# A fused attention and FFN layer on eight cores: where the first key tile's scores go, two key loads, the last maxima's placing, and the order of the head

## The chip, the cores and the metric

One Trainium2 chip, eight cores. Each core computes 256 of the 2048 tokens (core c has tokens c, c+8, c+16, ...), and keys and values of all tokens for itself; the cores don't talk to each other. The time of a run is the device time of the slowest core, in microseconds.

## What is computed

One layer on 2048 tokens of width 512, 16 heads of 32, in float32:

```python
q, k, v = (split_heads(x @ ternary(w).T) for w in (w_q, w_k, w_v))   # ternary: per group of 128, scale * {-1, 0, 1}
q, k = rope(q), rope(k)
probs = softmax(where(causal, -inf, q @ k.T * 32 ** -0.5))
x = layernorm(x + merge_heads(probs @ v) @ ternary(w_o).T)
x = layernorm(x + ((silu(x @ w_gate * s_gate) * (x @ w_up * s_up)) @ w_down) * s_down)
```

## The kernel before

Two programs follow each other on each core, each a block in which every engine has its own list of instructions, ordered by semaphores; all engines meet at the end of a block.

**The projections** (`project_program`, 0 to about 152 us). A product with float32 accuracy is made of three: each operand is split into a rounded high part and the low rest. So every weight tile n (0 to 3 of w_v, 4 to 7 of w_k, 8 to 11 of w_q) runs through a chain: load (SP), magnitude and sign (`magnitude_and_sign`, ACT L528, L529), mean magnitude by a product with a constant matrix (`mean_magnitudes`, PE L410, plain float32, two passes), scale and mask (`scale_and_mask`, DVE L644, L646), quantise (POOL L326), high part (`high_weights`, ACT L533), low part (`low_weights`, DVE L652). Token tiles have a high part (`high_tokens`, ACT L544) and a low part, by DVE (L657) for blocks 0 and 3 and by POOL (L335) for the others, there in between its `quantise` calls. PE computes the products in the order of `PRODUCTS` (`part`, L425): four tiles of values of token block 0, one step of 12 products for each of the four weight tiles; then values of block 1, keys of block 0, the queries, keys 1, values 2, keys 2, keys 3, values 3. Keys and queries are rotated on DVE (L667, L677, L687) and POOL (L354), rounded by ACT (L566, L572) and split by POOL (L368); SP stores the keys (L254, L256). From the values of block 2 on, scores for the running maxima of the softmax are computed between the products (`max_unit`, L468, L473): 48 units in two slots of PSUM, so a unit waits until the one before last is taken. DVE takes each (`take_max`): for the first key tile of a head group it copies (L695, four units: 0, 1, 8 and 9), for later ones it takes the larger (L699). At the end the maxima are turned (L484), negated (L706), turned back (L492) and placed in `q_stack`, by ACT for three head groups (L605) and by DVE for the last (L746). Six idle products (L520) end PE's list. SP ends with waits for the key stores (L313, L314) and the loads of key blocks 4 and 5 (`load_keys`, L113), which go into memory that the last value products read.

**Attention and FFN** (`attention_and_ffn_program`). For 64 steps e (four head groups of 16 key tiles) PE makes scores (L981, L986), ACT the exponential (L1205), DVE the sum (L1267, L1270), PE the value products (L1011). SP loads the remaining key blocks in the order of `LOADS`, each into one of six slots. Then come the output projection and the FFN (from L1055 on).

Of the kernel before, what the change touches and what calls it, by code (L numbers as in the profile page):

```python
# [68 lines left out]
NM = len(MAXIMA)  # L69

# [46 lines left out]
def project_program(nc, x_t, xq_t, w_t, rope, rope_q, hidden, parts, q_parts, v_all, q_hi, q_lo, tail_rows, mask, ident16,  # L117
# [8 lines left out]
    with ExitStack() as ctx:  # L126
# [43 lines left out]
        hi_stored, lo_stored = [sem(f"hi_stored{g}") for g in range(G)], [sem(f"lo_stored{g}") for g in range(G)]  # L170
        max_ready, max_taken, max_turned = sem("max_ready"), sem("max_taken"), sem("max_turned")
# [29 lines left out]
        def slot(m):  # L201
            return 4 + 2 * (m % 2)

# [16 lines left out]
        with nc.Block() as block:  # L220
            @block.sync
            def _(sp):
# [47 lines left out]
                sp.dma_start(hidden_t[:], hidden).then_inc(hidden_loaded, 16)  # L270
                for half in range(2):
                    load_x(2, half)
                load_w(8)
                load_w(9)
                load_rope(0)
                load_rope(1)
                for n in range(10, NW):
                    load_w(n)
# [37 lines left out]
                sp.wait_ge(prod_ready, NUMBER["v", 3, TB - 1] + 1)  # L316
                load_keys(sp, 4, parts, k_slots, k_loaded)
                load_keys(sp, 5, parts, k_slots, k_loaded)
# [85 lines left out]
            def _(pe):  # L404
# [7 lines left out]

                def part(product, k):
# [39 lines left out]
                def max_unit(m):  # L453
# [9 lines left out]
                    at_least(pe, max_taken, m - 1)  # L463
# [12 lines left out]
                def turn_maxima(g):  # L476
                    m = NM + g

                    pe.wait_ge(max_taken, NM)
# [22 lines left out]
                for n in range(KC):  # L502
                    mean_magnitudes(n)
                for k in range(KC):

                    pe.wait_ge(w_lo_done, k + 1)
                    wait_low_tokens(pe, 0, k)
                    for t in range(TB):
                        last = part(("v", 0, t), k)
                        if k == KC - 1:  # L510
                            last.then_inc(prod_ready, 1)
                    mean_magnitudes(KC + k)
# [4 lines left out]
                turn_back(3)  # L517
# [5 lines left out]
            def _(act):  # L523
# [49 lines left out]

                def place_queries(heads):
# [8 lines left out]
                for n in range(KC):  # L583
                    magnitude_and_sign(n)
                high_tokens(0, [0, 1])
                for n in range(NW):
                    if n:
                        if n + KC - 1 < NW:
                            magnitude_and_sign(n + KC - 1)
                    high_weights(n)  # L590
                    if n == 0:
                        high_tokens(0, [2, 3])
                    if n in (1, 2):
                        high_tokens(1, range(2 * n - 2, 2 * n))
                    if n == 4:
                        for t in range(TB):
                            copy_values(0, t)
# [14 lines left out]
                for product in PRODUCTS[2 * TB:]:  # L612
                    kind, b, i = product
                    u = TURN.get(product)
                    if kind == "v":
                        copy_values(b, i)
# [22 lines left out]
            def _(dve):  # L639
# [50 lines left out]
                def take_max(m):  # L690
                    j, gs = MAXIMA[m]
                    here, there = unit_view(m)
                    dve.wait_ge(max_ready, m + 1)
                    if j == 0:
                        nc.vector.tensor_copy(there, here).then_inc(max_taken, 1)  # L695
                    else:

                        dve.wait_ge(max_taken, UNIT[j - 1, gs[-1]] + 1)
                        nc.vector.tensor_tensor(there, here, there, ALU.max).then_inc(max_taken, 1)  # L699
# [14 lines left out]
                for n in range(NW + 1):  # L714
                    if n < NW:
                        scale_and_mask(n)
                    if 1 <= n <= KC:

                        low_tokens(0, n - 1)
                    if n:  # L720
                        low_weights(n - 1)
                    if n == 9:
# [19 lines left out]
                for g in range(G):  # L742
                    negate_maxima(g)

                dve.wait_ge(max_back, G)
                nc.vector.tensor_copy(q_stack[MROW:P, :, G - 1, :],  # L746
                                      ps[MROW:P, slot(NM + G - 1), 0:TQ].unsqueeze(1).to_broadcast([P - MROW, HG, TQ]))
# [763 lines left out]
```

## Time and profile before

| | us |
|---|---|
| three runs: median (lowest to highest) | 296.0 (294.14 to 296.73) |
| the profiled execution | 294.47 |
| span of its slowest core, 2 | 292.7 |
| spans of the others | 288.2 to 291.7 |

| engine, core 2 | busy us | share | instructions |
|---|---|---|---|
| PE | 267.3 | 91% | 2017 |
| PE weight load | 210.2 | 72% | 2017 |
| DVE | 210.0 | 72% | 312 |
| ACT | 141.4 | 48% | 239 |
| POOL | 125.1 | 43% | 118 |

The busy share is a mean over stages with different limits; which wait ends last is read in each stage. A span goes from the first to the last instruction of the program on a core; the run's own time is some 1.8 us longer than the slowest span.

### The profile page before, as it was taken

The page shows a single profiled execution, that of the slowest core. Times are in us where ns is not written, and L with a number is a line of the kernel's source. Part 1 is how long each engine was busy: PE and PEld are TensorE (multiplying, and loading weights), DVE is VectorE, ACT ScalarE, POOL GpSimd, SP SyncE. Part 2 cuts the span into 40 slices and gives each one's busy share as a digit, 9 for nine tenths or more (in the row PEclk, how much of TensorE's full clock was granted, in tenths as well). Part 3 has the DMA queues.
Part 4 walks back from the last instruction along what each step waited for, and adds up shares of the span by engine and source line. Part 5 has one row for each costly group of instructions (what it writes and reads, how often), then busy time and mean ns, then how long its engine had stood idle before and what let it go on. Part 6 is the DMA issues. An engine that isn't in the chain of part 4 may idle for free. (4 is left out here: it accounts for less than half of the span.)

```text
span 292.7 us, 5361 instructions; the slowest of 8 cores (288.2 to 292.7 us)
## 1 busy us (share of the span) xinstructions
PE 267.3 (91%) x2017; PEld 210.2 (72%) x2017; DVE 210.0 (72%) x312; ACT 141.4 (48%) x239; POOL 125.1 (43%) x118
## 2 busy tenths in 40 slices
PE   0789999989899999999979999999999999999990
PEld 0267677878567777778857677778786877999970
DVE  0499468969999899885457889899999754631135
ACT  1886583157222223186527557676675546333320
POOL 2379377699653358899000232040211014433224
PEclk9999999999999999999996999999999999999997
DMA  5963724177299942559999999999800000000001
GB/s 76 300 235 76 212 74 144 72 295 281 43 371 214 247 130 112 202 175 248 274 294 239 266 258 228 245 241 242 188 5 2 1 2 1 2 0 0 3 0 72
DMA packets 15002, 44.42 MB, mean 152 GB/s; under 512 B 1952, under 2 KB 2464, under 8 KB 13216
## 3 DMA queue, kind: packets, MB, share of 16 engines
q1 hardware_dynamic: 14976, 44.07, 55.3%
q8 instruction: 16, 0.26, 0.4%
q14 instruction: 10, 0.08, 0.1%
HBM read 29.38 MB, written 14.68 MB: 151 GB/s over the span
## 5 line engine op out<-in xcount | busy, mean ns | idle before, releaser
L1270 DVE TENSOR_TENSOR at_acc<-at_probs,at_acc 128x960 f32<-128x960 f32 (+14 forms) x60 | 49.5, 825 | 4.5 <-ACT at_probs L1205 0.2
L1205 ACT ACTIVATE at_probs<-ps 128x1024 f32<-128x1024 f32 (+7 forms) x64 | 38.4, 624 | 26.0 <-PE ps L986 21.6
L699 DVE TENSOR_TENSOR pj_run_max<-ps,pj_run_max 128x896 f32<-128x896 f32 (+11 forms) x44 | 38.7, 883 | 8.2 <-PE ps L473 6.3
L425 PE MATMUL ps<-wv_hi,xt_hi 128*128 128x512 f32 x64 | 30.1, 470 | 2.1 <-DVE wv_lo L652 2.1
L354 POOL TENSOR_TENSOR pj_rotated<-pj_rotated,pj_turned 128x512 f32<-128x512 f32 (+1 forms) x20 | 24.7, 1233 | 9.7 <-DVE pj_turned L687 9.3
L425 PE MATMUL ps<-xt_hi,wk_hi 128*128 128x512 f32 x64 | 27.6, 431 | 0.8 <-issue 0.8
L955 POOL TENSOR_TENSOR wv_lo<-v_all,wv_lo 128x256 fp32r<-128x256 f32 x15 | 14.3, 951 | 32.1 <-ACT wv_lo L1254 32.1
L1410 DVE SCALAR_TENSOR_TENSOR v_all<-ps,s_gu,v_all 128x256 f32<-128x256 f32 x15 | 7.3, 484 | 27.4 <-PE ps L1100 25.8
L468 PE MATMUL ps<-pj_q_diag,pj_k_hi 128*128 128x256 f32 (+8 forms) x96 | 24.8, 341 | 1.2 <-DVE pj_run_max L695 1.2
L326 POOL TENSOR_TENSOR v_all<-v_all,pj_run_max 128x512 f32<-128x512 f32 x12 | 17.3, 1439 | 19.5 <-DVE v_all L646 19.4
L572 ACT ACTIVATE pj_k_hi<-pj_rotated 128x512 fp32r<-128x512 f32 x16 | 10.1, 632 | 31.4 <-POOL pj_rotated L354 31.4
L425 PE MATMUL ps<-wv_lo,xt_hi 128*128 128x512 f32 x64 | 25.1, 393 | 0.0
L425 PE MATMUL ps<-xt_hi,wk_lo 128*128 128x512 f32 x64 | 25.1, 393 | 0.0
L425 PE MATMUL ps<-wv_hi,xt_lo 128*128 128x512 f32 x64 | 25.1, 392 | 0.0
L425 PE MATMUL ps<-xt_lo,wk_hi 128*128 128x512 f32 x64 | 25.0, 390 | 0.0
L916 POOL TENSOR_TENSOR at_w_abs<-at_w_abs,at_w_sign 128x512 f32<-128x512 f32 x4 | 5.6, 1395 | 42.6 <-DVE at_w_abs L1277 42.6
L1011 PE MATMUL ps<-at_probs,v_all 128*32 128x256 f32 (+15 forms) x512 | 23.2, 300 | 0.3 <-ACT at_probs L1205 0.3
L468 PEld LDWEIGHTS ps<-pj_q_diag,pj_k_hi 128*128 128x128 f32 x96 | 17.6, 188 | 5.8 <-DVE pj_run_max L695 1.6
L410 PE MATMUL ps<-v_all,mean_of 128*128 128x512 f32 x24 | 13.5, 670 | 8.8 <-ACT v_all L528 8.7
L368 POOL TENSOR_TENSOR pj_k_lo<-pj_rotated,pj_k_hi 128x512 fp32r<-128x512 f32 x16 | 21.0, 1320 | 0.0
L552 ACT ACTIVATE v_all<-ps 128x512 f32<-128x512 f32 x16 | 9.4, 591 | 20.8 <-PE ps L425 20.4
L1011 PEld LDWEIGHTS ps<-at_probs,v_all 128*32 128x32 f32 x512 | 11.9, 112 | 6.4 <-ACT at_probs L1205 3.7
(167 smaller groups left out, 617.2 us busy)
## 6 DMA issues: line engine op xcount, KB each, us to landing
parts<-pj_k_hi SPq DMA_DIRECT2D x32, 256.0 KB, 6.6
parts<-pj_k_lo SPq DMA_DIRECT2D x16, 256.0 KB, 6.3
xt_hi<-parts SPq DMA_DIRECT2D x5, 768.0 KB, 10.6
xt_lo<-parts SPq DMA_DIRECT2D x5, 768.0 KB, 10.8
v_all<-w_t SPq DMA_DIRECT2D x12, 256.0 KB, 7.5
x_raw<-x_t SPq DMA_DIRECT2D x6, 512.0 KB, 5.7
w_i<-w_ffn SPq DMA_DIRECT2D x4, 768.0 KB, 13.6
wk_lo<-parts SPq DMA_DIRECT2D x3, 768.0 KB, 13.0
```

What stands on the lines that cost most here:

```text
L326: nc.gpsimd.tensor_tensor(w_abs[:, n % 4, :], w_abs[:, n % 4, :], w_sign[:, n % 4, :], ALU.mult).then_inc(quant_done, 1)
L354: nc.gpsimd.tensor_tensor(rotated[:, u % 3, 0:w], rotated[:, u % 3, 0:w], turned[:, u % 2, 0:w], ALU.add).then_inc(rope_done, 1)
L368: nc.gpsimd.tensor_tensor(to, rotated[:, u % 3, 0:w], hi.bitcast(F32), ALU.subtract).then_inc(split_lo, 1)
L410: nc.tensor.matmul(ps[:, 4 + n % 4, :], mean_of[:], w_abs[:, n % 4, :], start=True, stop=True).then_inc(mean_ready, 1)
L425: last = nc.tensor.matmul(to, lhs, rhs, start=(k == 0 and n == 0), stop=(k == KC - 1 and n == 2))
L468: nc.tensor.matmul(to, k_hi[:, (b % 2) * G + g, (j % TB) * P:(j % TB + 1) * P], q_diag[:, h:h + heads, g, TQ - made:], start=True, stop=False)
L572: nc.scalar.activation(k_hi[:, (b % 2) * G + g, :], rotated[:, u % 3, :], ACT.Copy).then_inc(split_hi, 1)
L699: nc.vector.tensor_tensor(there, here, there, ALU.max).then_inc(max_taken, 1)
L955: nc.gpsimd.tensor_tensor(fuse_lo[:, o % 2, :], fuse[:, o % 2, :], fuse_hi[:, o % 2, :].bitcast(F32), ALU.subtract).then_inc(fuse_lo_done, 1)
L1011: last = nc.tensor.matmul(ps_y[rows, to, 0, seen(e)], v_all[:, j, g * P + h * HD:g * P + (h + 1) * HD], probs[:, e % PR, h, seen(e)], star ...
L1205: nc.scalar.activation(to, here[:, :, :, seen(e)], ACT.Exp, scale=SCALE).then_inc(exp_done, 1)
L1270: nc.vector.tensor_tensor(a, p, a, ALU.add).then_inc(added, 1)
```

## The change

1. **First key tile.** A list `FIRST_TILE` of the four units of key tile 0. ACT copies them into the running maxima (`begin_maxima`, semaphore `max_begun`), just ahead of its copies of the values; DVE passes them over. Waits for taken units count both semaphores (`wait_taken`).
2. **Two key loads and the last maxima.** Key blocks 4 and 5 are loaded at the start of the attention block, first in `LOADS`, no longer at the end of the projections. The placing of the last head group's maxima moves to the head of DVE's list in the attention block; PE's first value product waits for it (`maxima_placed`), since both use the same PSUM bank.
3. **The head.** PE multiplies two constant matrices 16 times ahead of the first mean product and 8 times after the second; the fourth mean product moves behind the first step of value products. ACT's order of magnitudes, token tiles and high parts changes, and with it the loads of weight tiles 8 to 11, which go ahead of query tokens and rotation tables. DVE makes the first low part of weights ahead of that of the tokens.

```diff
+FIRST_TILE = [m for m, (j, _) in enumerate(MAXIMA) if j == 0]
+        def wait_taken(eng, count):
+            begun = sum(m < count for m in FIRST_TILE)
+            at_least(eng, max_begun, begun)
+            at_least(eng, max_taken, count - begun)
 # SP
                 sp.dma_start(hidden_t[:], hidden).then_inc(hidden_loaded, 16)
+                load_w(8)
+                load_w(9)
                 for half in range(2):
                     load_x(2, half)
-                load_w(8)
-                load_w(9)
+                for n in range(10, NW):
+                    load_w(n)
                 load_rope(0)
                 load_rope(1)
-                for n in range(10, NW):
-                    load_w(n)
...
-                sp.wait_ge(prod_ready, NUMBER["v", 3, TB - 1] + 1)
-                load_keys(sp, 4, parts, k_slots, k_loaded)
-                load_keys(sp, 5, parts, k_slots, k_loaded)
 # PE
+                def warm_up(count):
+                    for _ in range(count):
+                        nc.tensor.matmul(ps[:, 0, 0:P], mean_of[:], ones[:], start=True, stop=True)
-                    at_least(pe, max_taken, m - 1)
+                    wait_taken(pe, m - 1)
-                for n in range(KC):
-                    mean_magnitudes(n)
+                warm_up(16)
+                mean_magnitudes(0)
+                mean_magnitudes(1)
+                warm_up(8)
+                mean_magnitudes(2)
                 for k in range(KC):
...
+                    if k == 0:
+                        mean_magnitudes(KC - 1)
                     mean_magnitudes(KC + k)
 # ACT
+                def begin_maxima(m):
+                    here, there = unit_view(m)
+                    act.wait_ge(max_ready, m + 1)
+                    act.wait_ge(sin_done, TURN["q", 0, G - 1] + 1)
+                    nc.scalar.activation(there, here, ACT.Copy).then_inc(max_begun, 1)
-                for n in range(KC):
-                    magnitude_and_sign(n)
-                high_tokens(0, [0, 1])
-                for n in range(NW):
-                    if n:
-                        if n + KC - 1 < NW:
-                            magnitude_and_sign(n + KC - 1)
+                magnitude_and_sign(0)
+                magnitude_and_sign(1)
+                high_tokens(0, [0])
+                high_weights(0)
+                magnitude_and_sign(2)
+                high_tokens(0, [1])
+                high_weights(1)
+                magnitude_and_sign(3)
+                high_tokens(0, [2])
+                magnitude_and_sign(4)
+                for n in range(2, NW):
+                    if n + KC - 1 < NW:
+                        magnitude_and_sign(n + KC - 1)
                     high_weights(n)
-                    if n == 0:
-                        high_tokens(0, [2, 3])
-                    if n in (1, 2):
-                        high_tokens(1, range(2 * n - 2, 2 * n))
+                    if n == 2:
+                        high_tokens(0, [3])
+                        high_tokens(1, [0])
+                    if n == 3:
+                        high_tokens(1, [1, 2])
                     if n == 4:
+                        high_tokens(1, [3])
                         for t in range(TB):
                             copy_values(0, t)
...
                     if kind == "v":
+                        for m in spans[product]:
+                            if m in FIRST_TILE:
+                                begin_maxima(m)
                         copy_values(b, i)
 # DVE
                 def take_max(m):
+                    if m in FIRST_TILE:
+                        return
                     dve.wait_ge(max_ready, m + 1)
-                    if j == 0:
-                        nc.vector.tensor_copy(there, here).then_inc(max_taken, 1)
-                    else:
-                        dve.wait_ge(max_taken, UNIT[j - 1, gs[-1]] + 1)
-                        nc.vector.tensor_tensor(there, here, there, ALU.max).then_inc(max_taken, 1)
+                    wait_taken(dve, UNIT[j - 1, gs[-1]] + 1)
+                    nc.vector.tensor_tensor(there, here, there, ALU.max).then_inc(max_taken, 1)
...
-                    if 1 <= n <= KC:
+                    if 2 <= n <= KC:
                         low_tokens(0, n - 1)
                     if n:
                         low_weights(n - 1)
+                    if n == 1:
+                        low_tokens(0, 0)
...
-                dve.wait_ge(max_back, G)
-                nc.vector.tensor_copy(q_stack[MROW:P, :, G - 1, :],
-                                      ps[MROW:P, slot(NM + G - 1), 0:TQ].unsqueeze(1).to_broadcast([P - MROW, HG, TQ]))
 # the attention block: SP, PE, DVE
-LOADS = [("keys", 6), ("ffn", 0), ("keys", 7), ("ffn", 1), ("keys", 9), ("keys", 8), ("keys", 10), ("keys", 11),
+LOADS = [("keys", 4), ("keys", 5), ("keys", 6), ("ffn", 0), ("keys", 7), ("ffn", 1), ("keys", 9), ("keys", 8), ("keys", 10), ("keys", 11),
...
                     pe.wait_ge(exp_done, e + 1)
+                    if e == 0:
+                        pe.wait_ge(maxima_placed, 1)
...
+                nc.vector.tensor_copy(q_stack[MROW:P, :, G - 1, :],
+                                      last_maxima.unsqueeze(1).to_broadcast([P - MROW, HG, TQ])).then_inc(maxima_placed, 1)
                 for e in range(NE):
                     add(e)
```

## Rows read from the trace of the kernel before

**Rows 1.** Spans of the cores: us, mean granted TensorE clock.
```profile
core 0: 291.7 us, clock 0.982
...
core 2: 292.7 us, clock 0.981
core 3: 288.2 us, clock 0.995
...
core 5: 291.7 us, clock 0.989
```

**Rows 2.** Waits of PE, core 2, 16 to 150: us in total, times, longest.
```profile
PE ps L425 <- issue: 1.2, 2, 0.8
```

**Rows 3.** Timeline of core 2: start, us, engine, line, out<-in, count [idle before <-releaser].
```profile
8.67 5.26 PE L410 MATMUL ps<-v_all,mean_of 128*128 128x512 f32 x8 [8.67 <-ACT v_all L528]
...
10.75 0.69 DVE L644 SCALAR_TENSOR_TENSOR pj_run_max<-ps,pj_run_max 128x512 f32<-128x512 f32 x1 [8.58 <-PE ps L410]
...
12.20 1.28 POOL L326 TENSOR_TENSOR v_all<-v_all,pj_run_max 128x512 f32<-128x512 f32 x1 [9.36 <-DVE v_all L646]
...
13.01 1.13 ACT L544 ACTIVATE xt_hi<-x_raw 128x512 fp32r<-128x512 f32 x2
...
14.05 0.61 ACT L533 ACTIVATE wv_hi<-v_all 128x512 fp32r<-128x512 f32 x1
...
14.69 1.33 DVE L652 TENSOR_TENSOR wv_lo<-v_all,wv_hi 128x512 fp32r<-128x512 f32 x1 [0.35 <-ACT wv_hi L533]
...
16.08 0.53 PE L425 MATMUL ps<-wv_hi,xt_hi 128*128 128x512 f32 x1 [2.15 <-DVE wv_lo L652]
...
18.99 1.02 PE L410 MATMUL ps<-v_all,mean_of 128*128 128x512 f32 x2
...
19.62 0.63 ACT L528 ACTIVATE v_all<-v_all 128x512 f32<-128x512 f32 x1 [0.78 <-DVE wv_lo L652]
...
20.87 1.61 POOL L326 TENSOR_TENSOR v_all<-v_all,pj_run_max 128x512 f32<-128x512 f32 x1 [0.19 <-DVE v_all L646]
```

**Rows 4.** Timeline of core 2, weight loads 8 and 9 and rotations' wait.
```profile
25.86 0.87 SPq L228 DMA_DIRECT2D v_all<-w_t  x2
...
33.01 0.63 ACT L528 ACTIVATE v_all<-v_all 128x512 f32<-128x512 f32 x1 [2.41 <-DMA v_all<-w_t]
...
63.60 0.47 PE L425 MATMUL ps<-xt_hi,wk_hi 128*128 128x512 f32 x1 [0.83 <-issue]
```

**Rows 5.** Timeline of core 2 at the first key tile; last row: group of exponentials.
```profile
78.00 2.34 DVE L695 COPY pj_run_max<-ps 128x1024 f32<-128x1024 f32 x2
...
79.26 0.69 PE L468 MATMUL ps<-pj_q_diag,pj_k_hi 128*128 128x480 f32 x2 [1.17 <-DVE pj_run_max L695]
...
80.85 0.60 ACT L552 ACTIVATE v_all<-ps 128x512 f32<-128x512 f32 x1 [3.87 <-PE ps L425]
...
L1205 ACT ACTIVATE at_probs<-ps 128x1024 f32<-128x1024 f32 x4 | 4.1, 1025 | 6.3 <-PE ps L986 6.3
```

**Rows 6.** Timeline of core 2 at the block's end; last row: a wait of SP.
```profile
150.12 1.64 PE L520 MATMUL ps<-pj_k_hi 128*128 128x512 f32 x6
...
150.41 1.23 DVE L746 CAST q_stack<-ps 32x1024 fp32r<-32x1024 f32 x1 [0.53 <-PE ps L492]
...
152.01 0.30 SPq L113 DMA_DIRECT2D xt_hi<-parts  x1
152.37 0.42 SPq L113 DMA_DIRECT2D xt_lo<-parts  x1
...
153.38 0.71 PE L981 MATMUL ps<-q_stack,xt_hi 100*128 100x256 f32 x4 [1.62 <-PEq L220]
...
SPq L314 <- DMA parts<-pj_k_lo: 0.6, 1, 0.6
```

**Rows 7.** Attention's start on core 3; stretches, clock third from the end: cores 2, 0.
```profile
150.68 0.71 PE L981 MATMUL ps<-q_stack,xt_hi 100*128 100x256 f32 x4 [0.45 <-PEq L220]
...
153.00:160.00 7.00, 6.62 (x48) 5.07 (x49) 4.42 (x5) 4.43 (x6) 0.10 (x1) 0.66 1.02 239
...
16.00:20.00 4.00, 3.27 (x7) 1.79 (x6) 3.50 (x6) 4.00 (x9) 0.89 (x1) 0.50 0.90 297
```

More of the change, by code:

```diff
@@ L170, in project_program @@
         hi_stored, lo_stored = [sem(f"hi_stored{g}") for g in range(G)], [sem(f"lo_stored{g}") for g in range(G)]
+        max_begun = sem("max_begun")
         max_ready, max_taken, max_turned = sem("max_ready"), sem("max_taken"), sem("max_turned")
@@ L477, in turn_maxima @@
                     m = NM + g
-                    pe.wait_ge(max_taken, NM)
+                    wait_taken(pe, NM)
                     at_least(pe, max_placed, g - 1)
@@ L516, in _ @@
                         mean_magnitudes(2 * KC + product[2])
-                turn_back(3)
+                assert slot(NM + G - 1) == 2 * S3
+                turn_back(G - 1)
                 for _ in range(6):
@@ L769 @@
 SG = 3
-LOADS = [("keys", 6), ("ffn", 0), ("keys", 7), ("ffn", 1), ("keys", 9), ("keys", 8), ("keys", 10), ("keys", 11),
+LOADS = [("keys", 4), ("keys", 5), ("keys", 6), ("ffn", 0), ("keys", 7), ("ffn", 1), ("keys", 9), ("keys", 8), ("keys", 10), ("keys", 11),
          ("keys", 12), ("ffn", 2), ("keys", 13), ("ffn", 3), ("keys", 14), ("keys", 15)]
-assert sorted(n for what, n in LOADS if what == "keys") == list(range(NS, G * NB))
+assert sorted(n for what, n in LOADS if what == "keys") == list(range(NB, G * NB))
 def attention_and_ffn_program(nc, out, parts, scales, s_down, w_ffn, x_own, v_all, tail_rows, mask, ident16, ones, mean_of,
@@ L832, in attention_and_ffn_program @@
         y_early, halves_added = sb("y_early", [P, P], F32), sem("halves_added")
+        maxima_placed = sem("maxima_placed")
+        last_maxima = ps_all[MROW:P, 2 * S3, 0:TQ]
         moved, moved_out = sb("moved", [P, 2, TQ], F32), sem("moved_out")
@@ L895, in _ @@
                     if what == "keys":
-                        was = max(t for t in range(n) if slot_of(t) == slot_of(n))
-                        sp.wait_ge(scores_ready, NJ * (was // NB) + LAST_USE[was % NB] + 1)
+                        was = max((t for t in range(n) if slot_of(t) == slot_of(n)), default=None)
+                        if was is not None:
+                            sp.wait_ge(scores_ready, NJ * (was // NB) + LAST_USE[was % NB] + 1)
                         load_keys(sp, n, parts, k_slots, k_loaded)
```

## The prediction

> **What bounds the kernel now.** I read the spans of the cores first [rows 1]: the slowest, core 2, takes 292.7 us, the fastest, core 3, 288.2, so the time is that of one late core and a gain counts only as far as the next-latest cores share it. Next came TensorE's waits from the first projection product (16 us) to the last (150 us): on core 2 the two gaps of together 1.2 us that the view calls "issue" [rows 2], the 1.17 us of [rows 5], and hardly another. TensorE is the bound there; whatever shortens its queue or closes a gap moves what follows. Then I read four places in the timeline. In the head [rows 3] the first product, at 16.08, is the end of a chain: magnitude on ACT, mean on PE (L410), scale on DVE (L644), quantise on POOL (L326), round on ACT (L533), low part on DVE (L652). In [rows 4] ACT stands 2.41 us for a weight load (issued 25.86, used 33.01); the low parts, and then the rotations on DVE and POOL, come that much later, and the two gaps of [rows 2], at 61 and 63.6, are PE waiting for a bank that the rotations free. In [rows 5] PE waits for DVE's copies of the first key tile. In [rows 6] PE is done with the block at 151.76 (150.12 + 1.64) and starts attention at 153.38. Last, the clock [rows 7]: it is granted at 1.00, or at 0.50 (2.4 and 1.2 GHz) for a few microseconds after PE has idled.
>
> **Part 1, the head.** The four mean products, eight passes, start at 8.67; from the first one's start to DVE's start are 2.08 us, while a later one's two passes take 1.02 [rows 3]. So the first runs at the low clock, though the record shows none. If the 16 warm-up products have raised it by then, DVE starts 1.05 us earlier, at 9.70; POOL's 1.28 us then end at 12.43. Before the change ACT rounds two token tiles at 13.01 and comes to the weight tile at 14.05; in the new order it has one token tile behind it and waits, so this rounding runs at 12.45. DVE's low part takes 1.33 as now, to 14.4; the token tile's low part, now behind it, 0.69 as DVE's other 128x512 pieces. First product: 15.1, a gain of 1.0 (bounds: 0 if the clock isn't up and ACT's order brings nothing, 1.6 if DVE's two parts were free).
>
> The fourth mean product, so far done in the wait before 16.08, now stands in PE's queue behind the first step: about +0.9, going by the two passes of 1.02 at 18.99, where a step of 12 products (16.08 to 18.99) is followed by its own mean product. From there PE works without a gap, about 3.6 us a step, so the 1.0 is given back: the net is about 0.
>
> The Trainium skill says of this clock (TensorE: Matmul & The Clock Gate, Part 1) that half rate is the default and activity releases it. By that rule the warm-up products do what this sum takes them to do; without them the first product would stand at 16.1 and the net would be +0.9. The rows on the first and the later mean products agree with it; the same rule carries the last rival.
>
> Against it stands a new wait: POOL runs `low_tokens(1, ...)` in between its `quantise` calls, and ACT now rounds those token tiles behind `high_weights(2)` and `high_weights(3)`, not beside `high_weights(1)`. POOL's `quantise(3)` queues behind that. Worked forward in ACT's pieces of 0.61 to 0.63: the magnitude pair of weight tile 5 stands at 19.62 and comes at best 0.4 sooner, to 20.4; the rounding of weight tile 2 ends at 21.0, the last token tile of block 0 at 21.6, tile 0 of block 1 at 22.2. POOL needs some 1.5 for its low part, so `quantise(3)` starts near 23.7 instead of 20.87 and ends at 25.0; rounding 0.61 and low part 0.69 bring 26.4. PE, with steps of 3.6, stands at this fourth step at 15.1 + 0.9 + 3 x 3.6 = 26.8. So the wait is covered by 0.4 us; without the cover (a low part of 1.33 instead of 0.69, say) it costs up to 0.9, and ACT's copies of the values, which come behind it, up to 0.5 more.
>
> **Part 2, the load order.** Weight tiles 8 and 9 are issued at 25.86 because the query tokens' load waits ahead of them for DVE; 10 and 11 stand behind the rotation tables, which wait for POOL. Both go ahead. The moved tables wait only for what is then done, and the query tokens follow two short issues, so nothing behind is late. ACT's 2.41 us go, but ACT gets there later by what POOL's order costs (between the 0.9 above and the 2.8 by which `quantise(3)` is late; I put it at 1.7). I take the rest, 0.7, off the chain that ends in the rotations; PE's wait there falls from 1.2 to 0.5. Head and loads together: -0.7 (bounds +1.0, POOL's order uncovered; -1.4, all of the wait and a bit of the head).
>
> **Part 3, the first key tile.** DVE copies the first two units at 78.00 (2.34 us for two); PE waits 1.17 for its bank, to 79.26, so it wanted to go on at 78.09 [rows 5]. ACT is idle for 3.87 before 80.85, that is from 76.98. The trace has no ACT copy of this shape; the nearest is the exponential, 128x1024 out of PSUM in 1025 ns; I take it, with 2.34/2 = 1.17 of DVE as the upper bound. The scores of the first unit are there by 77, since PE was to go on to the third at 78.09; so ACT's first copy runs from 77.0 to 78.05 and PE's gap falls from 1.17 to about 0.1: -1.0 (bounds -1.17, and -0.5 if ACT is held up by as much). Of the other two first-tile units no wait of PE stands in the view, so they bring nothing. DVE loses 4 x 1.17 us, which frees no one else.
>
> **Part 4, the end of the block.** All engines meet there. SP comes last: it waits for the last key store (L314), issues two key loads at 152.01 and 152.37 (0.30 and 0.42) and lets the others go near 153.0 [rows 6]. Without the loads SP is there near 152.0, PE at 151.76: attention begins near 152.5, -0.85. If the stores don't come earlier with the earlier products, this stays and part of 2 and 3 is lost; the stores are issued by ACT's and POOL's results, so they should. On core 3, where SP was ready before PE, PE waited only 0.45 us [rows 7] and nothing is to be had: bounds 0 and -0.97. DVE's 1.23 us of placing goes into the attention block, where DVE's first sum and PE's first value product wait for the first exponential anyway, which takes 1.03 [rows 5] and stands behind the first scores. Free; uncovered it would cost 1.2 once. The two loads now stand first in the next block, 0.3 us after it begins; their keys are those of the second head group, first used after the 16 key tiles of the first. Free as well; were they late, PE would stand there for what is missing.
>
> **Part 5, the clock behind the gap.** On core 2 the clock is at 0.66 over 153 to 160; from its first attention product to the end it takes 292.7 - 153.38 = 139.3 us, core 3, whose wait was 0.45, 288.2 - 150.68 = 137.5. The half-clock stretch costs 1.8. With a wait of some 0.8 instead of 1.62 I expect it to go more often than not.
>
> **The sum.** Core 2: -0.7 - 1.0 - 0.85 = -2.55, with the clock -4.35: 290.15 or 288.35. Core 5 (291.7), by the same terms: 289.1. Core 0 (291.7), with a head at half clock [rows 7], I count without part 2's gain and with 0.6, somewhat over half of the bound, at the block's end: 290.1, or less if that stretch goes. The slowest of eight thus stands near 289.5, -3.2 against 292.7. The profiled execution took 294.47, 1.77 more than its slowest span; it becomes 291.3. The three runs have a median of 296.0, 1.5 above the profiled one, as if some core was later still; 296.0 - 3.2 = 292.8.
>
> **Rivals.** (a) The forecast: 292.8, own range 291 to 294. Chance 0.55. (b) The stalls go, the half clock after the block's end stays on a late core: core 2 at 290.15, so 293.5. For it: attention's start keeps PE waiting for exponentials anyway. Against: core 3 kept its clock. 0.22. (c) The head loses what the loads give: head and loads from 0 to +1.0 (POOL's order uncovered), the maxima at -0.5 to -1.0, the end at -0.85: -0.35 to -1.85, so 294.2 to 295.7. For it: the cover is 0.4 us, and the low parts on DVE vary between 0.69 and 1.33. 0.15. (d) Slower: the new head leaves PE pauses between the warm-up products, the first mean product and the first step, and the clock falls into the projection. Core 0 shows it: half clock over all of 16 to 20 [rows 7], 2.0 us lost in those four. The Trainium skill's page named above makes half rate the state that follows idleness, which is this mechanism. Core 2 loses 0.34 x 7 = 2.4 in the 7 us at attention's start, so a stretch in the head may lose 2 to 3.4 if it goes on as long: 296.0 + 3.4 + 0.9 - 1.85 = 298.5 on a core that is already the latest; it decides from about 3 us of loss. Against: core 2 idled 2.15 us before 16.08 and kept full clock. 0.08.
>
> **How the numbers follow.** About 1% (3 us) is what a measurement of this kernel can tell from no change. Faster by over 1% is under 293.0: most of (a), 0.50. Slower by over 1% is the upper end of (d), 0.05. Within: 0.45. For the range the best case, core 5 with 1.4 + 1.17 + 0.97 gone, gives 288.2 and 291.5 by the median; with a run's own spread (294.1 to 296.7) the low end is 290.2, and (c) whole with a part of (d) the high end, 296.4.
>
> **What would show it.** Right: first product near 15.1, but the second step still near 19.6; no wait of ACT for a weight load near 33; PE's wait at the rotations under 0.6; no gap over 0.2 at the first key tile; PE's wait before attention under 1.0 on all cores; clock at 1.00 there. Wrong: a gap at the fourth weight step or at the first product of the second token block (POOL's order), a clock of 0.50 inside 8 to 20 on more than one core, or stores that hold SP as late as before.

## The result, and the profile after

Median of six runs 291.26 us (290.73 to 291.95); the kernel before, six runs beside it, 296.1. The ratio is 0.985, with an interval of 0.982 to 0.989 (the two medians alone give 0.984). The profiled execution took 290.73, its slowest span 288.9 (core 7), against 294.47 and 292.7. Times and ratios here and below, each ratio to the kernel before on the same chip, leave out executions in which some cores were disturbed; two profiles (the head alone, and the change without warm-up) have one such core in the attention block, and of them only the heads and the waits before attention are read.

The stages, each from the first row of its kind in a core's timeline, as a mean of the eight cores:

| stage, us | before | after | |
|---|---|---|---|
| start to the first magnitude (the first load) | 7.49 | 7.59 | +0.10 |
| to the first product | 8.58 | 7.09 | -1.49 |
| to the first key product | 28.82 | 29.96 | +1.14 |
| to the first unit of maxima | 29.90 | 29.56 | -0.34 |
| to the end of the last product | 74.01 | 72.66 | -1.35 |
| maxima turned back, idle products | 2.46 | 2.46 | 0 |
| PE's wait before attention | 1.34 | 0.58 | -0.76 |
| attention and output projection, to the first FFN product (below: attention) | 82.96 | 82.74 | -0.22 |
| the rest | 55.08 | 55.08 | 0 |
| span | 290.64 | 287.73 | -2.91 |

From the first magnitude to the first unit this is -0.68 in the mean, but the cores differ: -0.3 to -2.8 on cores 0, 2, 4, 5 and 6, while 1, 3 and 7 take longer than before, by 0.6, 0.1 and 1.3. Core 7 is now the slowest. Part of the mean is core 0's half clock in the head before [rows 7]. The six profiles that have the old head and the old loads show means of 66.7 to 68.1 us here, so that half a microsecond in this stretch says little.

Spans of the cores after; the latest is now within 2.3 us of the earliest, where [rows 1] have 4.5:

```profile
core 2: 286.8 us, clock 0.990
...
core 5: 286.6 us, clock 0.995
...
core 7: 288.9 us, clock 0.994
```

The head of core 2 in the timeline, against [rows 3]:

```profile
6.41 0.63 ACT L544 ACTIVATE v_all<-v_all 128x512 f32<-128x512 f32 x1 [4.40 <-DMA v_all<-w_t]
...
7.10 2.17 PE L415 MATMUL ps<-v_all,mean_of 128*128 128x512 f32 x4 [0.42 <-ACT v_all L544]
...
8.26 0.69 DVE L678 SCALAR_TENSOR_TENSOR pj_run_max<-ps,pj_run_max 128x512 f32<-128x512 f32 x1 [6.08 <-PE ps L415]
...
11.68 1.08 DVE L686 TENSOR_TENSOR wv_lo<-v_all,wv_hi 128x512 fp32r<-128x512 f32 x1 [0.93 <-ACT wv_hi L549]
...
13.51 0.47 PE L435 MATMUL ps<-wv_hi,xt_hi 128*128 128x512 f32 x1 [0.17 <-DVE xt_lo L691]
...
20.13 0.62 ACT L560 ACTIVATE xt_hi<-pj_rope_t 128x512 fp32r<-128x512 f32 x1
...
20.83 1.28 POOL L340 TENSOR_TENSOR xt_lo<-pj_rope_t,xt_hi 128x512 fp32r<-128x512 f32 x1 [4.40 <-ACT xt_hi L560]
...
20.84 1.02 PE L415 MATMUL ps<-v_all,mean_of 128*128 128x512 f32 x2
...
21.29 0.79 PE L435 MATMUL ps<-wv_hi,xt_hi 128*128 128x512 f32 x1
...
22.06 1.75 POOL L331 TENSOR_TENSOR v_all<-v_all,pj_run_max 128x512 f32<-128x512 f32 x1
...
23.84 0.63 ACT L549 ACTIVATE wv_hi<-v_all 128x512 fp32r<-128x512 f32 x1 [2.05 <-POOL v_all L331]
...
24.43 1.02 PE L415 MATMUL ps<-v_all,mean_of 128*128 128x512 f32 x2
...
25.25 0.50 PE L435 MATMUL ps<-wv_hi,xt_hi 128*128 128x512 f32 x1
```

From the first mean product to DVE it takes 1.16 us, where it took 2.08. But POOL stands 4.40 us for the token tile that ACT rounds at 20.13, and its fourth `quantise` (22.06) comes 8.55 behind the first product instead of 4.79; ACT stands 2.05 for that. The third step of products starts 0.45 behind its mean product (20.84, 21.29), the fourth 0.82 (24.43, 25.25): PE is 0.37 late there.

PE's waits on core 2 (in total, times, longest), and from the timeline the rotations' wait, against [rows 2, 4]:

```profile
PE ps L435 <- issue: 0.8, 1, 0.8
...
PE ps L435 <- ACT v_all L568: 0.2, 1, 0.2
PE ps L435 <- POOL xt_lo L340: 0.2, 1, 0.2
```

```profile
61.30 0.42 DVE L711 TENSOR_TENSOR pj_rotated<-ps,pj_run_max 128x256 f32<-128x256 f32 x1 [1.18 <-POOL pj_k_lo L373]
...
61.82 0.47 PE L435 MATMUL ps<-xt_hi,wk_hi 128*128 128x512 f32 x1 [0.84 <-issue]
```

The first key tile, against [rows 5], and the block's end on core 2, against [rows 6]:

```profile
75.08 1.92 ACT L595 ACTIVATE pj_run_max<-ps 128x1024 f32<-128x1024 f32 x2
...
76.14 0.70 PE L478 MATMUL ps<-pj_q_diag,pj_k_hi 128*128 128x480 f32 x2
...
148.86 0.30 SPq L114 DMA_DIRECT2D xt_hi<-parts  x1
148.89 1.23 DVE L1390 CAST q_stack<-ps 32x1024 fp32r<-32x1024 f32 x1 [2.19 <-PEq L228]
...
149.04 0.71 PE L1016 MATMUL ps<-q_stack,xt_hi 100*128 100x256 f32 x4 [0.45 <-PEq L228]
...
149.85 1.03 ACT L1243 ACTIVATE at_probs<-ps 128x1024 f32<-128x1024 f32 x1 [2.04 <-PE ps L1021]
```

PE's third unit starts at 76.14 without a wait. The two ACT rows overlap; one copy takes 1.018 us, by the group of the four:

```profile
L595 ACT ACTIVATE pj_run_max<-ps 128x1024 f32<-128x1024 f32 x4 | 4.0, 1018 | 1.5 <-PE ps L483 1.5
```

At the block's end the placing on DVE (148.89 to 150.12) lies beside the first exponential. PE waits 0.45. On core 7 it waits 1.23: ACT ends there at 149.15, the idle products at 149.93, the next block begins at 150.97, and what is left in between is SP's wait for the stores (total, times, longest):

```profile
SPq L322 <- DMA parts<-pj_k_lo: 6.8, 2, 6.5
```

### The profile page after: what moved, and what is told of

Read it like the earlier page. It is cut to its first block and busy times, and to the rows that moved or that the text cites. A ratio compares the mean times of both kernels' runs of the same rounds, so it can differ in the third digit from the quotient of the medians.

```text
span 288.9 us, 5499 instructions; the slowest of 8 cores (286.6 to 288.9 us)
## 1 busy us (share of the span) xinstructions
PE 271.4 (94%) x2065; PEld 215.3 (75%) x2065; DVE 204.1 (71%) x308; ACT 145.1 (50%) x243; POOL 123.3 (43%) x118
## 3 DMA queue, kind: packets, MB, share of 16 engines
HBM read 29.38 MB, written 14.68 MB: 153 GB/s over the span
## 5 line engine op out<-in xcount | busy, mean ns | idle before, releaser
L588 ACT ACTIVATE pj_k_hi<-pj_rotated 128x512 fp32r<-128x512 f32 x16 | 10.1, 632 | 30.5 <-POOL pj_rotated L359 30.4
L1049 PE MATMUL ps<-at_probs,v_all 128*32 128x256 f32 (+15 forms) x512 | 21.8, 286 | 0.3 <-ACT at_probs L1243 0.3
L435 PEld LDWEIGHTS ps<-wv_hi,xt_hi 128*128 128x128 f32 x64 | 12.0, 188 | 5.6 <-DVE wv_lo L686 1.5
L1049 PEld LDWEIGHTS ps<-at_probs,v_all 128*32 128x32 f32 x512 | 11.4, 109 | 6.1 <-ACT at_probs L1243 3.9
```

The costliest lines, as they stand in the source:

```text
L435: last = nc.tensor.matmul(to, lhs, rhs, start=(k == 0 and n == 0), stop=(k == KC - 1 and n == 2))
L1049: last = nc.tensor.matmul(ps_y[rows, to, 0, seen(e)], v_all[:, j, g * P + h * HD:g * P + (h + 1) * HD], probs[:, e % PR, h, seen(e)], star ...
```

## The experiments

**The first key tile alone.** The kernel before, with only this:

```diff
+                        for m in spans[product]:
+                            if m in FIRST_TILE:
+                                begin_maxima(m)
                         copy_values(b, i)
```

> The kernel before with the first part alone: ACT copies the four first-tile units, DVE passes them over. My theory (the parts add up, and PE's queue is the bound there): PE's gap at the first key tile, 1.17 us on every core before, falls under 0.2, and the stretch from the first unit's scores to the last projection product shrinks from 74.0 by 1.3 us on every core, as it did with the whole change (72.66); the wait before attention and the clock behind it stay as before. Time: 1.0 to 1.4 us under the kernel before. Rival (the head carries the whole gain): the stretch shrinks, but SP's wait for the key stores doesn't move, so attention begins when it did: 0 to -0.4 us.

Measured: ratio 1.000 (0.996 to 1.004). From the first unit to the last product 72.66 on all cores instead of 74.01, the whole gain; then PE waits 1.9 to 3.6 us on five cores, and all five have half clock behind it. Core 4 in the timeline, and its windows (last columns: granted clock, DMA share, GB/s):

```profile
148.70 1.64 PE L528 MATMUL ps<-pj_k_hi 128*128 128x512 f32 x6
...
151.76 0.30 SPq L114 DMA_DIRECT2D xt_hi<-parts  x1
152.12 1.21 SPq L114 DMA_DIRECT2D xt_lo<-parts  x1
...
153.93 1.19 PE L998 MATMUL ps<-q_stack,xt_hi 100*128 100x256 f32 x4 [3.58 <-PEq L228]
```

```profile
156.00:159.00 3.00, 3.00 (x24) 2.51 (x26) 2.23 (x3) 2.56 (x4) 0.00 (x0) 0.50 1.03 232
```

PE is done at 150.34; SP comes to its two loads at 151.76 and needs until 153.33 to issue them. On such cores what PE gains before the end of the block is lost while SP holds it. The stretch shrank as the theory had it, and the time did not, as the rival had it.

**The two loads and the placing alone.**

```diff
-                load_keys(sp, 4, parts, k_slots, k_loaded)
-                load_keys(sp, 5, parts, k_slots, k_loaded)
...
-                dve.wait_ge(max_back, G)
-                nc.vector.tensor_copy(q_stack[MROW:P, :, G - 1, :],
...
+                    if e == 0:
+                        pe.wait_ge(maxima_placed, 1)
```

> The kernel before with the second part alone: the loads of key blocks 4 and 5 and the last head group's placing move to the attention block. My theory: the wait of PE before attention falls from 0.5 to 2.1 us to 0.45 to 1.2 on all cores, and with it the half clock at attention's start goes (before on four of eight cores, 1.75 us each where it lasts 6.8 us): from the first attention product to the first FFN product 82.5 to 82.8 us on all cores, and 1.5 to 2.6 us under the kernel before. Rival (attention's start, not the wait, drops the clock): the wait shrinks, but two or more cores still take 84.2 us there, and the time falls by 0.4 to 0.9 only.

Measured: 0.995 (0.992 to 0.999). The wait is 0.45 to 0.92 on all cores, with no half clock recorded behind it; the attention block takes 82.48 on six of them, so the loads and the placing cost nothing there (cores 3 and 5 are below, under the hardware).

**The two together**, the head as before:

> The kernel before with ACT's copies of the first key tile and with the two key loads and the placing moved; the head as before. Theory (alone, the first key tile's gain ends in the wait for the stores and the two loads behind them, which is why it alone gave nothing): from unit 0 to the last product 72.66 instead of 74.0, wait before attention 0.45 to 1.3 on all cores instead of 1.9 to 3.6, no half clock, attention 82.75; so 1.34 + 0.3 to 1.2 less than before on each core and the sum is larger than the sum of the two alone: ratio 0.990. Rival (the two parts only add): the ratio of the two key loads alone, 0.995. Second rival (the stores themselves are late when the products end sooner): waits of 1.5 and more stay on most cores, with half clock behind them.

Measured: 0.992 (0.987 to 0.997). 72.65 to the last product, and the wait 0.45 to 0.49 on seven cores and 0.92 on the eighth. The tile's 1.35 us now arrives: the second part is its condition. The stages show it; the ratios' intervals overlap and do not.

**The head alone**, with the load order:

> The kernel before with the third part alone: warm-up products, ACT's and DVE's order, the load order of weight tiles 8 to 11. My theory: the first product comes 1.0 to 2.5 us earlier, near 14.7, but the fourth mean product (0.9) and POOL's late quantising give it back, so the first key product stands near 44.6 as before; the rotations' wait falls to 0.8; the clock drops behind the projections stay. Time: 0 to 0.8 us under the kernel before. Rival (the head carries the gain): 2 us or more under it, with the first key product 1.5 us earlier or more.

Measured: 0.995 (0.991 to 1.000). First magnitude to first product 7.09 on six cores (7.17 in the mean), to the first unit 66.69, the same as in the whole change (66.62; before 67.30). The ratio's interval takes in the theory's 0 to 0.8 us and the rival's 2; the first key product, at 44.2 in the mean, speaks for the theory.

**The change without the 24 warm-up products.**

```diff
-                warm_up(16)
-                warm_up(8)
```

> The changed kernel without its 24 warm-up products. My theory: the first mean product runs at the low clock again, its scale comes some 0.9 us later, the first product near 15.6, and everything behind it follows: 0.5 to 1.2 us slower than the changed kernel. Rival (ACT's and POOL's chain, not PE's clock, sets the first 45 us): the first product comes later but the first key product stays within 0.3 us: the same time as the changed kernel.

Measured: 0.994 (0.990 to 0.998). DVE starts 2.86 behind the first magnitude on every core, as before the change, instead of 1.85; the first product stands at 8.48 instead of 7.09 behind it, and half clock lies in the head of five cores. Core 1, windows (granted clock third from the end):

```profile
14.00:16.00 2.00, 1.37 (x3) 0.57 (x4) 2.00 (x3) 2.00 (x5) 0.37 (x1) 0.73 1.00 231
16.00:18.00 2.00, 2.00 (x6) 1.52 (x6) 2.00 (x4) 2.00 (x4) 1.14 (x1) 0.50 0.76 273
18.00:20.00 2.00, 2.00 (x6) 1.59 (x5) 1.00 (x1) 0.92 (x3) 0.46 (x1) 0.50 0.42 111
```

First magnitude to first unit is 68.82, so the warm-up is worth 2.2 us, more than the 0.5 to 1.2 expected: 1.4 at the first product, the rest clock. On the other three cores (0, 3 and 5) the record has no half clock, but the first products of the projection start 0.43 us apart there too, where the changed kernel has 0.23. Core 3, with a recorded clock of 1.00:

```profile
16.84 0.63 PE L435 MATMUL ps<-wv_hi,xt_lo 128*128 128x512 f32 x1
17.26 0.63 PE L435 MATMUL ps<-wv_lo,xt_hi 128*128 128x512 f32 x1
```

Without the warm-up the first product comes hardly sooner than before (8.48 for 8.58): by themselves the new orders of ACT and DVE bring nothing there.

**The load order alone**, in the kernel before:

```diff
+                load_w(8)
+                load_w(9)
                 for half in range(2):
                     load_x(2, half)
-                load_w(8)
-                load_w(9)
+                for n in range(10, NW):
+                    load_w(n)
                 load_rope(0)
                 load_rope(1)
-                for n in range(10, NW):
-                    load_w(n)
```

> The kernel before with the new order of the loads of weight tiles 8 to 11, query tokens and rotation tables; nothing else. Theory (in the old head POOL is not late, so the load order alone takes the whole wait at the rotations, and in the changed kernel the 0.82 us that is left of it is POOL's lateness): ACT no longer stands 2.4 us near 33; from the first key product to unit 0 28.5 to 28.6 us on all cores instead of 28.9 to 30.9, no gap of PE at 61 to 64; unit 0 up to 1.7 earlier on the late cores, and about as much of it at the end unless the stores hold attention: ratio 0.994 to 0.998. Rival (0.82 is the rotations' own, whatever the loads): 29.4 and one gap of 0.82 on all cores.

Measured: 0.994 (0.990 to 0.998). 28.6 from the first key product to the first unit on all cores, no wait at the rotations (PE's waits on core 2):

```profile
PE ps L425 <- DVE wv_lo L652: 1.7, 1, 1.7
PE ps L468 <- DVE pj_run_max L695: 1.2, 1, 1.2
PE ps L492 <- DVE pj_neg_max L706: 0.4, 1, 0.4
```

That stretch is 1.3 us shorter than before (29.90). First magnitude to first unit is 65.51, 1.8 less than before, of which some 0.2 is core 0's half clock in the head before. By either figure this order alone is worth more than the whole new head with it (0.7): what is left at the rotations in the changed kernel is of its own making. Here too the end of the block takes much of it: six cores wait 1.3 to 2.5 us there.

**The whole change again**, as a control on the chip of the next runs:

> The whole change, unaltered, on the chip of the next runs, so that they can be held against it. Theory (all three parts act, each stage by stage as in its first profile): first key product at 43.6 to 45.4 us, unit 0 some 29.55 later, last product 72.66 after that, wait before attention 0.45 on most cores and at most 1.3, no half clock behind it; ratio to the kernel before about 0.985. Rival (part of the 1.5% was the luck of one chip's day): 0.990 to 0.995.

Measured: 290.75, ratio 0.989 (0.985 to 0.994), which takes in the theory's 0.985 and the rival's range both. The stages repeat: first magnitude to first unit 66.67, wait 0.45 on all cores.

**The whole change with the old load order:**

> The whole change, but with weight tiles 8 to 11 issued in the old order: 8 and 9 behind the query tokens, 10 and 11 behind the rotation tables. Theory (the load order is what shortened the rotations' wait): ACT stands about 2 us for a weight load near 33 again; from the first key product to unit 0 it takes 30.0 to 30.3 us instead of 29.55; unit 0 is 0.5 to 0.7 later; the rest as in the whole change. Rival (ACT is late in the new head anyway, so the load would have come in time): 29.55 as in the whole change, time the same within 0.2 us. Second rival (the first product gains when the query tokens' loads do not stand behind two weight loads): unit 0 earlier.

Measured: 291.82, ratio 0.993 (0.990 to 0.995), 1.1 us above the control. 30.5 from the first key product to the first unit, instead of 29.55, and on core 2 three waits at the rotations. ACT's stand for a weight load is back too, but near 38 to 40, not at 33 as expected:

```profile
PE ps L435 <- issue: 1.6, 3, 0.8
```

```profile
40.03 0.63 ACT L544 ACTIVATE v_all<-v_all 128x512 f32<-128x512 f32 x1 [2.27 <-DMA v_all<-w_t]
```

**The whole change, token tiles sooner:** ACT rounds the last tile of block 0 and the first of block 1 ahead of weight tile 4's magnitude.

```diff
+                high_tokens(0, [3])
+                high_tokens(1, [0])
                 magnitude_and_sign(4)
...
                     if n == 2:
-                        high_tokens(0, [3])
-                        high_tokens(1, [0])
+                        high_tokens(1, [1])
                     if n == 3:
-                        high_tokens(1, [1, 2])
+                        high_tokens(1, [2, 3])
                     if n == 4:
-                        high_tokens(1, [3])
```

> The whole change, but ACT rounds the last token tile of block 0 and the first of block 1 one weight tile sooner, and the other three one step sooner too, so that POOL comes to its fourth product of magnitude and sign with its token tile done. Theory (POOL's order is what takes the head's gain back): that POOL instruction starts at 21 to 21.5 us instead of 22.1 to 23.4; the two small gaps of PE near 30 and 33 us (0.2 each on some cores) go; from the first projection product to the first key product 29.4 instead of up to 30.4 on the cores that begin earliest; unit 0 up to 0.9 us earlier on cores 1 and 2, nothing on the latest cores. The gap of 0.82 us at 62 to 63 us falls too if it is POOL's lateness carried on. Rival (the mean product that now stands behind the first step takes the gain, and POOL's lateness is covered): unit 0 the same within 0.1 us on all cores and the gap of 0.82 stays.

Measured: 289.10, ratio 0.985 (0.980 to 0.989), 1.65 us below the control. POOL and PE's waits on core 2:

```profile
16.50 1.70 POOL L340 TENSOR_TENSOR xt_lo<-pj_rope_t,xt_hi 128x512 fp32r<-128x512 f32 x1
18.92 1.60 POOL L331 TENSOR_TENSOR v_all<-v_all,pj_run_max 128x512 f32<-128x512 f32 x1 [0.72 <-DVE v_all L680]
```

```profile
PE ps L1016 <- PEq L228: 0.5, 1, 0.5
PE ps L502 <- DVE pj_neg_max L739: 0.4, 1, 0.4
PE ps L435 <- DVE xt_lo L691: 0.2, 1, 0.2
```

POOL's fourth `quantise` comes 5.3 behind the first product on all cores instead of 7.6 to 8.8. First to key product takes 29.38 instead of 30.02 in the control, key product to first unit 28.57 instead of 29.55, with no wait at the rotations; first magnitude to first unit is 65.0 on seven cores and 65.3 on the eighth. POOL's lateness had cost 1.6 us, 0.6 of it in the head and 1.0 at the rotations. The expectation put the head's share on the early cores alone and left the rest open.

**More idle products at the end of the block**, in the kernel before:

```diff
-                for _ in range(6):
+                for _ in range(11):
```

> The kernel before with 11 instead of 6 filler products behind the last maxima's turning; nothing else. Six take 2.46 us with the turning's rest, one takes 0.41 less nothing, so PE is busy 2.05 us longer and is then the last engine at the end of the block on every core: wait before attention 0.45 on all, however late the store is. Theory (the half clock behind the block follows from PE standing there): no granted 0.50 behind attention's start on any core, and the time from attention's first product to the first feed-forward product 82.5 on all, against 84.2 on cores 1 and 2 and 82.7 on 4 and 5 before. On a core that had waited 1.6 to 2.1 and lost 1.7 this gives 0.45 + 2.05 - 1.62 - 1.7, about -0.8; on a core that had waited 0.46 it costs 2.05. Time of the slowest core within 1 us of before. Rival (attention's own start, in which PE waits for the exponentials, makes the clock fall, with or without the wait): spells of 3.4 or 6.8 us stay on two to four cores, and every core is up to 2 us later: ratio 1.003 to 1.007.

Measured: 1.001 (0.997 to 1.004). The expectation's price was wrong: five products took 1.12 us, not 2.05. The wait is 0.45 on seven cores, 1.19 on core 0, and half clock lies behind none; core 2:

```profile
153.00:156.00 3.00, 2.55 (x23) 2.31 (x22) 0.54 (x1) 1.60 (x2) 0.10 (x1) 1.00 1.02 232
156.00:159.00 3.00, 3.00 (x44) 2.13 (x47) 2.70 (x4) 2.98 (x5) 0.00 (x0) 1.00 1.01 232
```

The products cost 1.12 and give about as much back: 0.8 of wait in the mean and what the half clock had cost.

**Fewer idle products**, with the token tiles sooner:

```diff
-                for _ in range(6):
+                for _ in range(3):
```

> The whole change with ACT's token tiles one step sooner (as in the run before it) and with three filler products at the block's end instead of six. Eleven of them took from the last product 3.58 us where six took 2.46, so one takes 0.22 and three fewer 0.67. Theory (PE's own fillers end last there now, ACT some 0.6 and the stores up to 2 us before them): the wait before attention stays at 0.45 to 0.6 and attention starts 0.5 to 0.65 earlier on the cores whose stores are done; no half clock behind it; time 0.5 below the run with six, about 0.983 of before. Rival (the fillers are what keeps the clock): spells of 0.50 behind attention's start on some cores, 1.7 us later there, and the time 1 us above the run with six.

Measured: 289.47, ratio 0.987 (0.980 to 0.994), on another chip than the run with six, and no better. The last filler ends 0.70 earlier, but four cores wait 0.81 to 1.37 for the stores, and two of them, 0 and 4, fall to half clock: attention 84.2 instead of 82.74. Core 0:

```profile
146.17 0.94 PE L536 MATMUL ps<-pj_k_hi 128*128 128x512 f32 x3
148.29 0.10 POOL L974 MEMSET at_half<- 128x1 f32 x1 [13.87 <-POOLq L228]
...
148.48 1.00 PE L1016 MATMUL ps<-q_stack,xt_hi 100*128 100x256 f32 x4 [1.37 <-PEq L228]
```

```profile
151.00:154.00 3.00, 3.00 (x24) 2.22 (x26) 2.52 (x3) 2.63 (x4) 0.00 (x0) 0.50 1.03 243
```

The first key products are slow at once: 1.00 us for four, where they took 0.71. So the idle products bridge the wait for the stores, and half clock comes behind such a wait: attention's start alone, which every core has, brings none.

**Four more ACT copies**, kernel before:

```diff
+                        for n in range(4):
+                            nc.scalar.activation(spare_out[:, n], ones[:, 0:64], ACT.Copy)
```

> The kernel before with four more ACT copies (128x64, into a place that nothing reads) where ACT is idle ahead of the last value copy; nothing waits for them. In the kernels in which ACT writes the first key tile, attention takes 0.27 us longer on every core: the exponential of the 16th key tile starts 0.29 after the last thing it can be seen to wait for. Theory (it hangs on the number of instructions that ACT has run, four more there): attention 82.75 in this run too where no half clock lies in it. Rival (it comes from the copies' results or waits, or from DVE's four fewer): 82.48 as before.

Measured, in one run: 82.47 to 82.52 on seven cores, as before (82.73 on core 0, with a spell of half clock). The theory on ACT's count falls; see the last section.

## Why the prediction was right, and where it was not

**The size.** The slowest core was put at 289.5 and came to 288.9, the profiled execution at 291.3 and came to 290.73. The other 1 us of the 1.5 by which 292.8 lies above 291.26 is that the median of the runs lay 1.5 above the profiled one before, which was carried over unchanged: after the change it is 0.5. On the control's chip the slowest span of the kernel before ran from 290.1 to 293.9 in its runs, that of the changed one from 288.3 to 288.9. The waits at the block's end and the clock behind them, which changed from core to core, are nearly gone.

That the sum came out so well is in part luck. Core 2's four terms were put at -0.7, -1.0, -0.85 and -1.8, together -4.35; they measured -0.34, -1.35, -1.17 and -1.46, together -4.32: each is off by a third of a microsecond, two one way and two the other. Core 2 is lower by another 1.5 because its first load came that much sooner, which is no work of the change. The slowest core is now 7, which the sum did not look at.

**The head and the loads, -0.7: the sum held, a step did not.** Core 2's first product came 7.09 instead of 8.18 behind its first magnitude, 1.09 sooner for the 1.0 foretold; that it stood at 13.51 and not at 15.1 is the first load, which was there at 6.41 instead of 7.90. DVE's share was 1.01 for 1.05. The 0.9 for the fourth mean product fits: the first step, behind which it stands, takes 4.15 instead of 3.50, and the first key product comes 29.38 behind the first product with the token tiles sooner, 28.49 with the old head and the new loads; no run moves it alone. Without the warm-up DVE starts 2.86 instead of 1.85 behind the first magnitude, on every core. The prediction took the Trainium skill's rule for this (TensorE: Matmul & The Clock Gate, Part 1: half rate is the default and activity releases it), and the trace agrees.

The step that failed is "the wait is covered by 0.4 us". The lateness was sized well (`quantise(3)` 8.6 behind the first product, measured 8.55 on core 2), but it was not covered. Two terms of the cover were off: the sum gives this instruction 1.3 us, where its own row before has 1.61 [rows 3] and it now takes 1.75; and PE is ready for the fourth step 11.4 behind the first product, not 11.7. So core 2 is 0.37 late there; on cores 0, 1, 5 and 6 the step is on time. PE's small waits for POOL's low part and ACT's copies are the sign that the prediction named as wrong, and the run with the token tiles sooner puts 0.6 on them. The loads' term had the mirror error: 1.7 of ACT's 2.41 was to be lost to the lateness. Measured, the load order alone is worth 1.3 there and POOL's lateness gives 1.0 of it back, so 0.84 of wait is left on core 2 instead of 0.5. The whole of head and loads is -0.68 in the mean and -0.34 on core 2: in the mean the two errors cancel.

**The first key tile, -1.0, bound -1.17: too small.** It is 1.35 on every core, alone as with the rest. The ACT copy was priced right (1.02 us, estimated from the exponential's 1.025), but the remaining gap of 0.1 isn't there, and PE's sequence moves up by 1.29 at that place, 0.12 more than the wait that the view showed. The bound took that wait for all that could be had; where the rest comes from is not shown.

**The block's end, -0.85.** Core 2 went from 1.62 to 0.45, -1.17, past the bound of -0.97: with the two loads gone SP is no longer last there, and 0.45 is what is left where PE itself is. That the stores come earlier with the products holds for seven cores; core 7 kept 1.23, over the 1.0 that was asked of all. The loads and the placing are free, as costed, but for the cores that lost time to late key tiles (last section).

**The clock, -1.8.** No core has half clock behind the block's end; on core 2 attention went from 84.23 to 82.77, -1.46. The idle products bear the mechanism out from both sides: with eleven no core falls to half clock, with three two cores do, and the counts over all runs (last section) agree. Most of the rest of the 1.8 is the 0.27 below, which no step foresaw.

**The rivals.** (b) did not happen. (c) had the right mechanism, POOL's order uncovered, but at 1.6 us it was less than what the loads and the first product gave, in the mean; on core 7 the head and the loads did lose 1.3. (d) did not happen with the warm-up; without it, it did on five cores by the recorded clock and on all by the pace of the products, in the place named.

The best version is the change with the token tiles sooner: 289.10, 0.985 (0.980 to 0.989) on a chip where the change itself has 0.989.

## What to carry to other kernels

When one engine's order is changed, follow each moved result into the queue of the engine that consumes it: POOL's in-order list turned a token tile that came one place later into 1.6 us of PE's time, most of it some 40 us further on. A gain in front of a point where all engines meet counts only if the last engine there is freed too; try such parts singly and in pairs. Price an instruction by its own row: of a cover of 0.4 us, 0.3 was lost by giving `quantise` 1.3 where its row has 1.61. The size of a wait in the view is not a firm bound for what goes with it.

## What was not expected of the hardware

Waits and clock: over the fourteen profiles of this case (112 cores) none of the 80 waits before attention of up to 0.99 us had a granted clock of 0.50 near attention's start; of the 32 from 1.01 to 3.6 us, 16 had. The long spells (6.8 us) made attention 1.4 to 1.75 us longer (2.2 on one core), the short ones (3.4 us) 0 to 0.3. What decides among the 32 stays open.

Some cores lost time in the attention block at full clock, all in runs on other chips than the first profile's: 1.0 on core 0 with the old load order, 2.1 on core 0 with eleven idle products, 1.7 and 0.7 on cores 3 and 5 of the run with the two loads, 1.1 and 0.6 on cores 1 and 3 of the run with the first key tile and the two loads, 0.7 on core 2 of the run with the first key tile alone. On four of these seven PE's waits name a key tile's load, with 0.8 to 1.7 us; the first of them, between 150 and 225:

```profile
PE ps L1016 <- DMA wk_hi<-parts: 1.7, 2, 0.9
```

The DMA share is about 1.0 for much of that block (the windows above), so the loads seem to have little to spare. On the other three cores (both of the run with the two loads, and the one with eleven idle products) the view names no load, and the cause is only likely the same. Such cores occur with the two loads moved and without.

In every kernel where ACT copies the first key tile attention takes about 0.27 us longer on cores without half clock (82.7 for 82.48), and in no other. The exponential of the 16th key tile starts later behind its last product (idle 0.60, before 0.32). Core 2 after, then core 3 before:

```profile
166.67 0.22 ACT L1243 ACTIVATE at_probs<-ps 128x64 f32<-128x64 f32 x1 [0.60 <-PE ps L1049]
```

```profile
168.02 0.23 ACT L1205 ACTIVATE at_probs<-ps 128x64 f32<-128x64 f32 x1 [0.32 <-PE ps L1011]
```

ACT's number of instructions is not the cause; what is stays open.
